# Graph layer with a normalized adjacency: four loads without VectorE sums at the head of a row, and the degree on ScalarE from row 7

### What is the reference?

```python
h = jnp.maximum(_layernorm(x, axis=-1), 0.0)           # x: 8192 x 64
A = adj.at[idx, idx].add(1.0)                          # adj: 8192 x 8192, float32
d = jax.lax.rsqrt(A.sum(axis=1))                       # degree of every row
A_hat = d[:, None] * A * d[None, :]
out = A_hat @ (h @ W + b)
mean, var = out.mean(axis=0), out.var(axis=0)
out = (out - mean) * jax.lax.rsqrt(var + 1e-5) * gamma + beta
return x + jax.nn.leaky_relu(out, negative_slope=0.01)
```

### Which lines change?

At most four, no longer two, of a row's pieces lead it. Rows 10, 11 and 12 have one, no and no piece; there 3, 4 and 4 blocks that would be read again after row 15, of a column whose degree was finished two rows earlier, are read at the head of the row and multiplied there; rows 7, 8 and 9 keep their two, one and one pieces as the only ones. The degree of the row before is asked for at the first of these steps. VectorE sums a row's pieces (`farsum`) at the fold, one block earlier than before. From row 7 on the degree is written by ScalarE, and where such a row has pieces, a matmul with the identity puts `farsum` into `dps`. Three durations of the plan's model and the point at which two slots are reserved are changed as well.

```diff
--- before.py
+++ after.py
@@ -13,6 +13,8 @@
 SLOTS = 25
 HELD = 21
 LATE_ROW = 13
+LEAD = 4
+ACT_DEGREE = 7
 BANKS = 7
 RESTART_BANK = {0: 0, 1: 6}
 LN_BANKS = (5, 6)
@@ -46,6 +48,17 @@
 AGAIN_ROWS = [g for g in range(2, G) if g + BAND[g] < G - 1] + [0, 1]
 
 
+def early_again():
+
+
+    early, left = {}, [(g, c) for g in AGAIN_ROWS for c in range(g + BAND[g] + 1, G)]
+    for r in range(8, LATE_ROW):
+        known = [gc for gc in left if gc[1] <= r - 2]
+        early[r] = known[:max(0, LEAD - len(far_pieces(r)))]
+        left = [gc for gc in left if gc not in early[r]]
+    return early
+
+
 def far_pieces(g):
 
 
@@ -64,7 +77,7 @@
 
 
     lower, far = list(range(g)), far_pieces(g)
-    lead, far = far[:2], far[2:]
+    lead, far = far[:LEAD], far[LEAD:]
     n = len(lower) + len(far)
     at = {-(-(i + 1) * n // g) - 1: c for i, c in enumerate(lower)}
     order = lead + [at[t] if t in at else far.pop(0) for t in range(n)]
@@ -87,8 +100,12 @@
         return steps[-1]
 
     adds = fars = 0
+    early = early_again()
     for g in range(G):
         order = row_order(g)
+        first_step = len(steps)
+        for gc in early.get(g, ()):
+            new_step("again", *gc, -1)["fars"] = fars
         blocks = sum(not isinstance(c, tuple) for c in order)
         nth = 0
         for t, c in enumerate(order):
@@ -106,10 +123,11 @@
                     step["load"]["split"] = g
                 step["folds"] = nth == blocks - 1
                 step["closes_row"] = nth == blocks
-            if t == 0 and g >= 1:
-                step["deg"] = g - 1
             step["fars"] = fars
-    again = [(g, c) for g in AGAIN_ROWS for c in range(g + BAND[g] + 1, G)]
+        if g >= 1:
+            steps[first_step]["deg"] = g - 1
+    read = [gc for gcs in early.values() for gc in gcs]
+    again = [(g, c) for g in AGAIN_ROWS for c in range(g + BAND[g] + 1, G) if (g, c) not in read]
     again[XT_AT:XT_AT] = [None, None]
     half = 0
     for t, gc in enumerate(again):
@@ -124,7 +142,7 @@
 
 
 LOAD, TURN, FIRST, ADD, CLOSE, FOLD, PIECE = 2.49, 2.6, 1.25, 2.5, 1.5, 0.75, 2.1
-PRODUCT, COLD, PART, DEGREE, SCALE = 1.97, 3.6, 2.9, 1.5, 2.8
+PRODUCT, COLD, PART, DEGREE, SCALE = 1.97, 3.6, 3.6, 1.9, 3.2
 
 
 def make_plan(steps):
@@ -202,9 +220,9 @@
 
     for step in steps:
         ld = step["load"]
-        if (step["g"], step["t"]) == (LATE_ROW, 0) and step["kind"] != "again":
+        if (step["g"], step["t"]) == (LATE_ROW, 0) and not reserved:
             reserve()
-        if step["kind"] in ("again", "xt") and len(reserved) == 1:
+        if step["deg"] == G - 1:
             reserve()
             reserve()
         while min(free_at.values()) > now["load"] - 2 * LOAD and pe_step(min(free_at.values())):
@@ -228,7 +246,7 @@
             now["act"] = max(now["act"], ld["land"]) + PIECE * size
             free_at[s] = now["act"]
         elif step["kind"] == "tile":
-            if step["block"] == 1 and step["g"] >= 1 and far_pieces(step["g"] - 1):
+            if step["block"] == 1 and 1 <= step["g"] <= ACT_DEGREE:
                 while step["g"] - 1 not in y_at:
                     assert pe_step(float("inf"))
             took = CLOSE if step["closes_row"] else FIRST if step["block"] == 1 else ADD
@@ -244,7 +262,7 @@
                 waiting.append(dict(kind="deg", g=g, seq=-1, ready=lambda g=g, at=at: at if g in parts_done else None))
         elif step["kind"] == "again":
             ld["sum_end"] = ld["land"]
-            enqueue_product(ld, True)
+            enqueue_product(ld, step["t"] >= 0)
     while waiting:
         assert pe_step(float("inf"))
     assert len(products) == G * G
@@ -525,10 +543,14 @@
                 wait_load(pe, ld)
                 if g >= 1:
                     pe.wait_ge(deg_ready, g)
+                with_far = g >= ACT_DEGREE and far_pieces(g)
+                if with_far:
+                    pe.wait_ge(far_summed, g + 1)
+                    nc.tensor.matmul(dps[:, 0:RB], ident, farsum[:, g % 2], start=True, stop=False)
                 for k in range(RB // 2):
                     for r in range(RB):
                         nc.tensor.matmul(dps[:, r:r + 1], tile(ld)[:, k, P * r:P * (r + 1)], ones[:, 0:1],
-                                         start=k == 0 and r == 0, stop=False)
+                                         start=k == 0 and r == 0 and not with_far, stop=False)
 
             def degree(g):
                 pe.wait_ge(summed, closing_load[g]["summed"])
@@ -628,7 +650,7 @@
                                                     accum_out=farpart[:, g % 2, k + r, at:at + 1])
                     last.then_inc(far_done, 1)
                 g = step["deg"]
-                if g is not None and not far_pieces(g):
+                if g is not None and g >= ACT_DEGREE:
                     act.wait_ge(deg_mm, g + 1)
                     nc.scalar.activation(deg[:, g % 2], dps[:, 0:RB], ACT.Identity, bias=ones[:, 0:1]).then_inc(deg_ready, 1)
                 if (step["g"], step["t"]) == EVAC_AT:
@@ -675,17 +697,18 @@
                         if g >= 1:
                             dve.wait_ge(deg_mm, g)
                         link(nc.vector.tensor_tensor(rs[:], racc[:, 0], racc[:, 1], ALU.add))
+                        if pieces := far_pieces(g):
+                            dve.wait_ge(far_done, step["fars"])
+                            nc.vector.tensor_reduce(farsum[:, g % 2].unsqueeze(2),
+                                                    farpart[:, g % 2, :, 0:pieces[-1][4] + 1],
+                                                    AX.X, ALU.add).then_inc(far_summed, 1)
                     if step["closes_row"]:
                         wait_rest(dve, ld)
                         for k in range(2, RB):
                             dve.wait_ge(summed, sums)
                             nc.vector.tensor_tensor(rs[:], rs[:], tile(ld)[:, k], ALU.add).then_inc(summed, 1)
                             sums += 1
-                        if pieces := far_pieces(g):
-                            dve.wait_ge(far_done, step["fars"])
-                            nc.vector.tensor_reduce(farsum[:, g % 2].unsqueeze(2),
-                                                    farpart[:, g % 2, :, 0:pieces[-1][4] + 1],
-                                                    AX.X, ALU.add).then_inc(far_summed, 1)
+                        if g < ACT_DEGREE:
                             dve.wait_ge(deg_mm, g + 1)
                             dve.wait_ge(far_summed, g + 1)
                             nc.vector.scalar_tensor_tensor(deg[:, g % 2], dps[:, 0:RB], 1.0, farsum[:, g % 2],
```

### What does the profiler show before the change?

How to read it: one execution, slowest core, us unless ns; L and a number is a source line. 1 busy time by engine, 2 the same in 40 slices (tenths; PEclk the granted TensorE clock), 3 DMA queues, 4 the chain that set the end, 5 groups by cost and what they waited for, 6 DMA issues and landing times.

```text
span 815.9 us, 11697 instructions
## 1 busy us (share of the span) xinstructions
PE 604.1 (74%) x4836; PEld 467.6 (57%) x4836; DVE 527.1 (65%) x552; ACT 135.5 (17%) x181; POOL 65.6 (8%) x62
## 2 busy tenths in 40 slices
PE   0344556465656769797778896979898989999893
PEld 0233344253545657585657585858676666788661
DVE  1783874446465869898979889899999950100213
ACT  3704934342322020101010000000000000000102
POOL 0122010000000000100000101010100011111300
PEclk9999566868695959797969696989897989999997
DMA  9999999999999999999999999999999999999994
GB/s 370 422 419 420 421 420 420 422 418 420 403 423 414 420 412 415 412 417 415 419 391 422 371 415 367 414 415 408 420 420 421 418 419 421 420 419 422 420 419 164
DMA packets 50564, 332.31 MB, mean 407 GB/s; under 512 B 5456, under 2 KB 5712, under 8 KB 14416
## 3 DMA queue, kind: packets, MB, share of 16 engines
q1 hardware_dynamic: 50224, 331.37, 98.7%
q10 hardware_dynamic: 288, 0.20, 0.1%
HBM read 329.45 MB, written 2.10 MB: 406 GB/s over the span
## 4 chain that ended last, share of the span: by engine, by line
issue 32%; PE 25%; DVE 24%; DMA 14%; POOL 3%; ACT 1%; DVEq 0%; ACTq 0%; POOLq 0%; SPq 0%
PE acc L518 23%; DVE racc L670 19%; DMA tiles<-adjt_dram 13%; POOL tiles L467 2%; DMA tiles<-consts_dram 1%; PE dps L536 1%; POOL dinv L471 1%; DVE rs L682 1%; PE dps L545 1%; POOL y L475 1%; DVE tiles L710 1%; DVE tiles L701 1%; DVE tiles L703 0%; DVE rs L677 0%; PE acc L563 0%
## 5 line engine op out<-in xcount | busy, mean ns | idle before, releaser
L518 PE MATMUL acc<-tiles,y 128*64 128x256 f32 x4096 | 491.7, 400 | 40.9 <-POOL y L475 20.6
L670 DVE TENSOR_TENSOR racc<-racc,tiles 128x1024 f32<-128x1024 f32 x340 | 418.0, 1229 | 58.2 <-DMA tiles<-adjt_dram 37.5
L518 PEld LDWEIGHTS acc<-tiles,y 128*64 128x64 f32 x4096 | 356.3, 145 | 156.8 <-issue 49.5
L627 ACT ACTIVATE tiles<-tiles 128x2048 f32<-128x2048 f32 (+3 forms) x68 | 105.5, 1553 | 246.2 <-DMA tiles<-adj_dram 246.2
L530 PE MATMUL dps<-cst,tiles 128*128 128x1 f32 x256 | 49.9, 325 | 74.7 <-DMA tiles<-adjt_dram 74.7
L530 PEld LDWEIGHTS dps<-cst,tiles 128*128 128x128 f32 x256 | 48.8, 293 | 81.4 <-DMA tiles<-adjt_dram 81.4
L730 DVE TENSOR_TENSOR tiles<-acc,rs 128x256 f32<-128x256 f32 x16 | 6.7, 417 | 111.7 <-PE acc L518 111.7
L471 POOL TENSOR_TENSOR dinv<-deg,power 128x4 f32<-128x4 f32 x16 | 20.7, 1296 | 546.7 <-DVE deg L691 352.0
L536 PE MATMUL dps<-cst,rs 128*128 128x1 f32 x128 | 29.8, 354 | 26.5 <-DVE rs L682 26.5
L665 DVE TENSOR_TENSOR racc<-tiles 128x1024 f32<-128x1024 f32 x16 | 19.6, 1227 | 40.2 <-DMA tiles<-adjt_dram 39.6
L536 PEld LDWEIGHTS dps<-cst,rs 128*128 128x128 f32 x128 | 28.5, 328 | 27.7 <-DVE rs L682 27.7
(11 more groups left out here) (41 smaller groups left out, 150.2 us busy)
## 6 DMA issues: line engine op xcount, KB each, us to landing
tiles<-adjt_dram SPq DMA_DIRECT2D x239, 1024.0 KB, 15.5
tiles<-adj_dram SPq DMA_DIRECT2D x45, 1024.0 KB, 17.7
tiles<-adjt_dram SPq DMA_DIRECT2D x34, 512.0 KB, 16.0
tiles<-adj_dram SPq DMA_DIRECT2D x12, 768.0 KB, 15.1
tiles<-xn_dram SPq DMA_DIRECT2D x1, 2048.0 KB, 8.1
tiles<-xt_dram SPq DMA_DIRECT2D x2, 1024.0 KB, 17.6
out_dram<-tiles SPq DMA_DIRECT2D x4, 256.0 KB, 2.6
out_dram<-tiles SPq DMA_DIRECT2D x2, 512.0 KB, 2.7
```

The source lines that it names most:

```text
L518: mm = nc.tensor.matmul(row[F * h:F * (h + 1), :], y[:, RB * u["c"] + k, :], tile(ld)[:, k, HALF * h:HALF * (h + 1)], start=opens and k == ...
L627: last = nc.scalar.activation(piece(ld)[:, r], piece(ld)[:, r], ACT.Copy, accum_out=farpart[:, g % 2, k + r, at:at + 1])
L670: nc.vector.tensor_tensor(racc[:], racc[:], tile(ld)[:, 2 * a:2 * a + 2], ALU.add).then_inc(summed, 1)
```

### What were the times without the change?

| | |
|---|---|
| time, median of 3 runs | 818.37 us (815.56 to 821.98) |
| profiled execution, its time | 817.73 us |
| profiled execution, its span | 815.9 us |
| TensorE busy | 604.1 us (74%) |
| VectorE busy | 527.1 us (65%) |
| ScalarE busy | 135.5 us (17%) |
| GpSimd busy | 65.6 us (8%) |
| HBM read, written | 329.45 MB, 2.10 MB |
| mean rate over the span | 406 GB/s |

### What did the forecast say?

The prediction took transfers, at about 421 GB/s, to bound the kernel, with 7.2 us lost in four dips at row ends. About 5.5 us back gave 818.4 - 5.5 = 812.9 us, predicted as 813 us, 80% range 807 to 820.

### Faster or slower?

The kernel now needs 2.3% more time.

The change made the kernel slower: 837.47 us median (833.63 to 842.28, 6 runs) against 818.61 us for the kernel before in the same set (815.56 to 821.98), a ratio of 1.0228 with a 95% interval of 1.0201 to 1.0254. That is 18.9 us. The profiled execution spans 835.9 us; its granted clock is 0.849 on average.

What follows compares the result with a forecast made beforehand.

Steps and rivals of the forecast that it cites:

- Transfers bound the kernel, and what is lost is lost at the ends of rows: Whole kernel away from start and end: transfers move about 421 GB/s; the four largest dips, at row ends, lose 7.2 us.
- How late VectorE ends a row decides the dip: Row ends: products that free buffers need the row's degree, whose matmuls end VectorE's row; SyncE waited 371.5 us for products.
- Four loads without sums give VectorE about 10 us to catch up, and about 5.5 of the 7.2 us of dips come back: Rows 10 to 12: four loads without sums at each head, about 10 us for VectorE; about 5.5 us expected back.
- The wait of 2.1 us leaves VectorE from row 7: Before VectorE writes the degree: it stood 2.1 us per row, 23.0 us in eleven rows; gone from row 7.
- The second readings have products that can run while TensorE waits for a degree: TensorE's waits for a degree: second readings' products can run then, so its clock may stay up; no size given.
- The end keeps its length: Row 13 onward: order stays as before and the end of the kernel keeps its length, with no gain or loss.
- The strongest way to a slower time, 825 us by second readings that hold buffers behind products: Second readings take scarce buffers and hold them behind queued products; dips double, 825 us. Slower by over 1%: chance 0.10.

### Why was the prediction wrong?

The prediction was 813 us, from the sum 818.4 - 5.5, with a range of 807 to 820; the time was 837.5 us. The main cause of the slower time is two new costs of nearly equal size, and neither was in the sum. A matmul that waits for VectorE, which adds the sums of a row's pieces (the far sums), was put at the front of TensorE's half sum, its sum over half of a row's closing block; with it moved behind the half sum, and nothing else changed, the kernel took 829.8 us, 7.7 us less. And the end of the kernel became bound by TensorE; with half the matmuls of fifteen late products left out, the changed kernel took 829.1 us, 8.4 us less, while the same cut left the kernel before at 818.1 us, its products waiting for their loads. Together they are 16.1 of the 18.9 us, if they add; the two were not undone in one kernel.

Point by point:

- *Transfers bound the kernel, and what is lost is lost at the ends of rows.* That held for the kernel before, up to its end: its last products wait about 0.5 us each for their loads. It no longer holds for the changed kernel's end, where TensorE runs products for 10.56 us without a gap after the loads have landed.
- *How late VectorE ends a row decides the dip.* That is half of it. What frees buffers is the degree, and TensorE's part of the degree was taken as the fixed tail behind VectorE. A part of it, 16 matmuls of 3.55 us in all, had been running while VectorE still summed. The change put a matmul ahead of it that needs the far sums, which VectorE writes right after it has added its two running sums (the fold), and so laid it end to end with VectorE's row: 2.6 us between VectorE's end and the last matmuls at row 7, where with the matmul moved it was 0.05 us. This term was missing from the sum, though the diff shows the wait. The Trainium skill, in "PSUM — Partial Sum Buffer", section "Engine vs sequencer instructions", states that matmuls start and complete in program order. This case's traces agree: at row 7 TensorE stood 9.0 us at the one waiting matmul, and the half sum behind it started at 336.7 us, where it started at 332.1 us with that matmul moved.
- *Four loads without sums give VectorE about 10 us to catch up, and about 5.5 of the 7.2 us of dips come back.* This step failed. Nothing came back: the shortfalls of the four deepest dips from 421 GB/s, 304 GB/s over 10 us each before, add to 578. VectorE's first additions of the rows waited 89.8 us for data in place of 40.2 us, so what it was given it spent idle; of the 49.6 us more, at most 27.4 us are the moved loads' own transfers (an estimate, eleven at 2.49 us). After the end of row 9, from 420 us on, it was busy for 1.26 of 10 us. A buffer that holds a second reading comes free only with its product, and TensorE's program has that after the degree of the row that is ending; how much of the dips this makes was not isolated. With the second readings moved ahead, and the degree, the leading pieces and the plan's durations as before, the kernel took 826.2 us, and at the ends of rows 9, 10 and 11 the rate still fell to 256, 276 and 289 GB/s. The first of the four dips, after row 7, comes ahead of any second reading: it is 299 GB/s, and 378 with the far-sum matmul moved.
- *The wait of 2.1 us leaves VectorE from row 7.* It left: VectorE's wait before the degree fell from 23.0 to 16.0 us, 7.0 us for four rows, and ScalarE now writes the degree in nine rows, at 265 ns each. It bought nothing that shows: with the far-sum matmul moved behind the half sum and ScalarE writing the degree the kernel took 829.8 us, with VectorE writing it as before 828.6 us. And the way it was done cost the 7.7 us above: without the second readings, but with the degree as changed, the kernel took 826.1 us.
- *The second readings have products that can run while TensorE waits for a degree.* They hardly did. At the end of row 9 TensorE stands 8.0 us behind the far-sum matmul, and the second readings' products are placed behind the degree in its program; whether their data would have allowed an earlier place was not tried. The granted clock of the 10 us from 420 us on is 0.50, the lower level of 1.2 GHz, after TensorE had been busy for 2.08 of the 10 us before.
- *The end keeps its length.* This step failed as well, and cost 8.1 us by the traces. Eleven loads taken from the end free it of 11 x 2.49 = 27.4 us of transfers, but TensorE is freed only of its products. In the program the end after row 15's degree holds 58 products in place of 68, which at 1.95 us each is 19.5 us; the stretch from row 15's scaling to the last instruction shrank from 148.7 to 129.4 us, that is by 19.3 us. With the second readings moved but the rest as before, the program has 56 products there, 12 fewer, and the stretch shrank by 23.6 us, again 12 x 1.95 us nearly. Transfers and TensorE had been nearly level there: TensorE was busy for 49.93 us between 700 and 750 us before.
- *The strongest way to a slower time, 825 us by second readings that hold buffers behind products.* It was partly right, and too small: the second readings alone bring 7.8 us, which are lost in part at the ends of rows and in part at the end (by their trace 5.8 us and 3.8 us of 9.6 us; a trace is one execution, so this split is rough). The other half of the loss is a mechanism that the prediction did not name.

About 3 us stay unassigned. Four leading pieces and the changed durations of the plan were not run alone. The changed kernel scales row 6 of `y` 2.6 us later than the kernel before. Without the second readings the kernel has the same loads and products as the changed one up to row 9, and there row 6 comes 2.9 us earlier than in the changed kernel; so a difference of that size between two traces has no cause shown.

### What carries over to other kernels?

When work is moved out of a last stretch, price that stretch for each engine: here transfers and TensorE were nearly level in it, and moving a load ahead gave back only TensorE's time for its product. When a term is folded into a chain of accumulating matmuls, put the matmul whose operand comes last at the end of the chain: here everything issued behind it waited with it. Slack handed to an engine gave nothing here, because its next input came later as well.

### What did the runs show of the hardware?

The half sum took 3.55 to 3.57 us whether it ran hidden behind VectorE or after it, with a granted clock of 0.60 around it in the first case and 0.50 in the second; all that the wrong place cost was the overlap. One matmul of 0.56 us, issued once in each of four rows ahead of other work, moved the whole kernel by 7.7 us. Leaving out half of the matmuls of a product that waits for its load did not always shorten it: 8 matmuls took 1.08 us at a granted clock of 1.00 and 1.98 us after it had fallen (0.57 over 10 us), where 16 had taken 1.95 us.
